# A selective state-space block between two feed-forward halves: another slot table, sums one slot behind the product, and the carried state entered pair by pair

**Trace summary.** How to read it: one execution, slowest core, us unless ns; L and a number is a source line. 1 busy time by engine, 2 the same in 40 slices (tenths; PEclk the granted TensorE clock), 3 DMA queues, 4 the chain that set the end, 5 groups by cost and what they waited for, 6 DMA issues and landing times. The chain is left out here.

```text
span 4776.7 us, 37547 instructions
## 1 busy us (share of the span) xinstructions
PE 3991.7 (84%) x9232; PEld 1700.7 (36%) x9232; DVE 4298.0 (90%) x3568; ACT 2855.6 (60%) x5589; POOL 3521.1 (74%) x3194
## 2 busy tenths in 40 slices
PE   4678797978989798897978989797897978879676
PEld 1233343433334243343434334343343433334232
DVE  3499999899999999989999998989999999999995
ACT  1466666656665666666656666666666666666552
POOL 2286968778686786968778686886868778696784
PEclk8889898989999899998989999898998989999898
DMA  2302012120121212012121211212012120211200
GB/s 57 111 24 98 25 42 91 38 100 27 59 72 42 95 31 100 27 40 91 40 98 31 79 48 47 91 36 98 29 36 96 40 93 31 92 39 40 78 18 13
DMA packets 123337, 279.79 MB, mean 59 GB/s; under 512 B 20576, under 2 KB 20576, under 8 KB 123120
## 3 DMA queue, kind: packets, MB, share of 16 engines
q1 hardware_dynamic: 123120, 277.41, 17.6%
HBM read 242.72 MB, written 34.64 MB: 58 GB/s over the span
## 5 line engine op out<-in xcount | busy, mean ns | idle before, releaser
L491 POOL TENSOR_TENSOR bx<-u,b_all 128x1024 f32<-128x1024 f32 x1024 | 2412.4, 2360 | 709.6 <-DVE hs L1059 684.1
L1059 DVE TENSOR_TENSOR_SCAN hs<-hs,bx 128x1024 f32<-128x1024 f32 x1024 | 2343.1, 2288 | 229.8 <-ACT hs L619 149.8
L784 PE MATMUL ys<-prod,ident 128*128 128x512 f32 x4096 | 2011.7, 632 | 535.7 <-DVE zs L1019 452.7
L784 PEld LDWEIGHTS ys<-prod,ident 128*128 128x128 f32 x4096 | 798.1, 201 | 1608.4 <-issue 951.7
L619 ACT ACTIVATE hs<-dt,neg_a 128x512 f32<-128x512 f32 x2048 | 1331.6, 682 | 33.1 <-ACT states L615 0.2
L1036 DVE TENSOR_TENSOR prod<-hs,c_all 128x1024 f32<-128x1024 f32 x1024 | 1246.5, 1217 | 15.2
L615 ACT ACTIVATE states<-hs 128x2 f32<-128x2 f32 x1022 | 173.8, 170 | 1116.7 <-DVE prod L1036 1113.1
L748 PE MATMUL post_bank<-w_out,zs 128*128 128x512 f32 x1024 | 461.9, 594 | 13.7 <-DVE post_x L921 11.3
L748 PE MATMUL xb<-xnT,w_in 128*128 128x512 f32 x1024 | 464.2, 596 | 5.4 <-ACT zs L682 4.1
L748 PE MATMUL pre_bank<-xnT,w_in 128*128 128x512 f32 x1024 | 460.9, 593 | 2.1 <-ACT zs L682 2.1
L748 PE MATMUL post_bank<-ffn_wT,post_qT 128*128 128x512 f32 x512 | 273.7, 685 | 106.5 <-ACT post_qT L575 106.5
(11 more groups left out here) (120 smaller groups left out, 3524.8 us busy)
## 6 DMA issues: line engine op xcount, KB each, us to landing
w_in<-in_L_attn_W_in SPq DMA_DIRECT2D x256, 256.0 KB, 2.6
b_all<-params_d SPq DMA_DIRECT2D x128, 512.0 KB, 5.3
c_all<-params_d SPq DMA_DIRECT2D x128, 512.0 KB, 5.2
pre_x<-in_L_attn_x SPq DMA_DIRECT2D x64, 256.0 KB, 2.8
skip_d<-pre_l SPq DMA_DIRECT2D x64, 256.0 KB, 2.0
post_x<-skip_d SPq DMA_DIRECT2D x64, 256.0 KB, 2.7
out_dram<-post_x SPq DMA_DIRECT2D x64, 256.0 KB, 2.2
dt_raw<-params_d SPq DMA_DIRECT2D x16, 256.0 KB, 3.4
```

The costliest lines, as they stand in the source:

```text
L491: pool.tensor_tensor(bx[:, (m + 1) % 2, :, :], u[:, k % 2, :].rearrange("p (o t) -> p o t", o=1).to_broadcast((P, 2, BT)), b_all[:, 2 * q: ...
L784: ins = pe.matmul(ys[:, :], ident[:, :], prod[:, pair % PRODS, h, :], start=i + h == 0, stop=i + h == PAIRS)
L1059: dve.tensor_tensor_scan(hs[:, m % RING, :, :].rearrange("p h t -> p (h t)"), hs[:, m % RING, :, :].rearrange("p h t -> p (h t)"), bx[:, m ...
```

**Starting point.**

| what | us |
|---|---|
| median of 3 runs | 4778.19 (4777.85 to 4785.04) |
| the profiled execution, its own time | 4778.5 |
| its span in the trace | 4776.7 |
| VectorE (DVE) busy | 4298.0 (90%) |
| TensorE (PE) busy | 3991.7 (84%), mean granted clock 0.924 |
| GpSimd (POOL) busy | 3521.1 (74%) |
| ScalarE (ACT) busy | 2855.6 (60%) |
| VectorE's scans, 1024 | 2343.1 busy, 229.8 idle before them |
| VectorE's products with C, 1024 | 1246.5 busy, 15.2 idle before them |
| first scan starts, last scan starts | 210.3, 4706.4 |

**Computes.**

```python
x = L0_attn_x                                   # (4, 2048, 512) f32
x = x + 0.5 * ffn(layernorm(x), weight, bias)   # x and weight rounded to an fp6 grid in blocks of 32
x = x + mamba(layernorm(x), ...)
x = x + 0.5 * ffn(layernorm(x), weight, bias)

def mamba(x):                                   # 1024 channels, 16 states each
    xn = rmsnorm(x) * norm_w
    xc, z = split(xn @ W_in)                    # 512 -> 2 x 1024
    xc = silu(causal_conv4(xc) + conv_b)
    dt_raw, B, C = split(xc @ W_x)              # 1 + 16 + 16 columns
    dt = softplus(dt_raw * w_dt + b_dt)
    h_t = exp(dt * A) * h_(t-1) + dt * B * xc   # scan over 2048 steps, per channel and state n
    y = sum over n of h * C
    y = (y + xc * D_param) * silu(z)
    return y @ W_out + x
```

**Change tried.** Slot numbers of the side work are set anew: the work on the next block begins 15 slots ahead of it in place of 11, the 16 input projections spread over slots 24 to 51 in place of 28 to 50, and the second feed-forward half steps 6 slots from tile to tile in place of 8. The sums over n run one slot behind the product in place of two, and the gate moves from the third slot of a channel tile to its second; in the slot after the gate TensorE does its side work ahead of the sums. At a block's first channel tile the state is added to the first column of B pair by pair, each when its own part of B has landed, in place of all at once; the first column itself goes by a small store to memory and a broadcast load in place of a copy on GpSimd. ScalarE's `first_column` is split in two: the decay of the first column comes a slot earlier, and the reset of that column one slot after it was.

```diff
@@ -41,28 +41,28 @@
-AHEAD = -11
+AHEAD = -15
 X_LOAD, X_STATS, X_RSTD, X_QUANT, X_TRANS, X_EVAC, X_FFN, X_RES, X_RSTD2, X_NORM2, X_STORE, X_TRANS2, X_EVAC2 = (
     AHEAD + i for i in (0, 2, 3, 4, 8, 9, 10, 13, 14, 15, 16, 16, 17))
 PRE_STEP = 7
-IN_SLOT = [28, 31, 34, 37, 40, 43, 46, 49, 29, 32, 35, 38, 41, 44, 47, 50]
+IN_SLOT = [24, 28, 31, 35, 38, 42, 45, 49, 26, 30, 33, 37, 40, 44, 47, 51]
 IN_TURN = [sorted(IN_SLOT).index(m) for m in IN_SLOT]
-SILU_SLOT = [38, 38, 38, 47, 47, 47, 53, 53]
-Z_SILU_SLOT = [8, 8, 15, 15, 15, 21, 21, 21]
-PROJ_SLOT = [45, 46, 46, 48, 49, 50, 54, 54]
-W_SLOT = (0, 27)
+SILU_SLOT = [37, 37, 37, 47, 47, 47, 53, 53]
+Z_SILU_SLOT = [6, 6, 6, 12, 12, 12, 20, 20]
+PROJ_SLOT = [38, 39, 41, 48, 49, 50, 54, 54]
+W_SLOT = (0, 23)
 PARAM_SLOT, DT_SLOT = 56, 59
 Y_LOAD, Y_OUT, Y_RES, Y_RSTD, Y_QUANT, Y_TRANS, Y_EVAC, Y_FFN, Y_LAST, Y_STORE = (
-    5, 3, 7, 8, 12, 16, 17, 17, 19, 20)
-POST_STEP = 8
+    4, 3, 5, 6, 7, 12, 13, 13, 14, 15)
+POST_STEP = 6
 OUT_PARTS = 2
 DT_ADD_SLOT, U_SLOT = 61, 62
-SUMS = [(-2,), (-1,), (), (0, 1), (2,), (3,), (4,), (5,)]
-GATE = 2
+SUMS = [(-1,), (), (0, 1), (2,), (3,), (4,), (5,), (6,)]
+GATE = 1
 SHARED = 4
 STATS, MOMENTS, ABSMAX, RSCALE = range(1, 5)
@@ -151,6 +151,7 @@
         params_d = nc.dram_tensor("params_d", [NP, BT], f32, kind="Internal").ap()
+        first_b_d = nc.dram_tensor("first_b_d", [NS, 1], f32, kind="Internal").ap()
         skip_d = nc.dram_tensor("skip_d", [SKIPS, TILES, P, DM], f32, kind="Internal").ap()
@@ -241,7 +242,8 @@
         first_decay_ready = sem("first_decay_ready")
         reset_set = sem("reset_set")
         state_decayed = sem("state_decayed")
-        first_b_kept = sem("first_b_kept")
+        first_b_stored = sem("first_b_stored")
+        first_b_loaded = sem("first_b_loaded")
         state_in_b = sem("state_in_b")
         first_b_scaled = sem("first_b_scaled")
         first_u_set = sem("first_u_set")
@@ -353,10 +355,17 @@
                     for q in range(PAIRS):
                         wait(sp, c_loaded[q], nb * 16)
                         wait(sp, b_loaded[q], nb * 16)
+                    wait(sp, first_b_loaded, nb * 16)
+                    with nc.allow_non_contiguous_dma(reason="one column of sixteen rows"):
+                        sp.dma_start(first_b_d, params[1:1 + NS, 0:1]).then_inc(first_b_stored, 16)
                     sp.dma_start(params_d, params).then_inc(params_stored, 16)
                     wait(sp, params_stored, (nb + 1) * 16)
                     wait(sp, softplus, (nb * CH - 1) * SP_STEPS + 2)
                     sp.dma_start(dt_raw[:, :], params_d[0:1, :].to_broadcast((P, BT))).then_inc(dt_raw_loaded, 16)
+                    wait(sp, first_b_stored, (nb + 1) * 16)
+                    wait(sp, first_b_scaled, nb * CH)
+                    sp.dma_start(first_b[:, :], first_b_d.rearrange("n o -> o n").to_broadcast((P, NS)))\
+                        .then_inc(first_b_loaded, 16)
                 for q in range(PAIRS):
                     if m == PARAM_SLOT + max(q, 1):
                         wait(sp, bx_ready, nb * SLOTS - PAIRS + q + 1)
@@ -460,33 +469,40 @@
                 b, k = divmod(g, CH)
                 u0 = u[:, k % 2, 0:1]
-                if k == 0:
-                    for q in range(PAIRS):
-                        pool.wait_ge(b_loaded[q], (b + 1) * 16)
-                    wait(pool, state_in_b, g)
-                    pool.tensor_scalar(first_b[:, :], b_all[:, :, 0], 1.0, None, ALU.mult).then_inc(first_b_kept, 1)
                 pool.wait_ge(first_decay_ready, g + 1)
                 wait(pool, state_kept, (b - B_SZ) * SLOTS + (k + 1) * PAIRS)
-                wait(pool, state_in_b, g)
+                wait(pool, state_in_b, g + b * (PAIRS - 1) + (PAIRS - 1 if k else 0))
                 pool.tensor_tensor(kept_state[:, :], first_decay[:, :], states[:, b % B_SZ, k * NS:(k + 1) * NS],
                                    ALU.mult).then_inc(state_decayed, 1)
                 pool.wait_ge(u_ready, g + 1)
-                pool.wait_ge(first_b_kept, b + 1)
+                pool.wait_ge(first_b_loaded, (b + 1) * 16)
                 pool.tensor_scalar(scaled_b[:, :], first_b[:, :], u0, None, ALU.mult).then_inc(first_b_scaled, 1)
                 pool.wait_ge(first_b_scaled, g + 1)
                 pool.memset(u0, 1.0).then_inc(first_u_set, 1)
                 pool.wait_ge(state_decayed, g + 1)
-                wait(pool, bx_ready, g * PAIRS)
-                pool.tensor_tensor(b_all[:, :, 0], scaled_b[:, :], kept_state[:, :], ALU.add).then_inc(state_in_b, 1)
+                if k:
+                    wait(pool, bx_ready, g * PAIRS)
+                    pool.tensor_tensor(b_all[:, :, 0], scaled_b[:, :], kept_state[:, :], ALU.add)\
+                        .then_inc(state_in_b, 1)
+
+            def carry_into_pair(b, q):
+
+                pool.wait_ge(b_loaded[q], (b + 1) * 16)
+                pool.tensor_tensor(b_all[:, 2 * q:2 * q + 2, 0], scaled_b[:, 2 * q:2 * q + 2],
+                                   kept_state[:, 2 * q:2 * q + 2], ALU.add).then_inc(state_in_b, 1)
             def next_pair(b, m):
                 k, q = divmod((m + 1) % SLOTS, PAIRS)
                 n2 = b * SLOTS + m + 1
+                g = b * CH + (m + 1) // PAIRS
                 if q == 0:
-                    carry_in(b * CH + (m + 1) // PAIRS)
-                    pool.wait_ge(first_u_set, b * CH + (m + 1) // PAIRS + 1)
-                    pool.wait_ge(state_in_b, b * CH + (m + 1) // PAIRS + 1)
+                    carry_in(g)
+                    pool.wait_ge(first_u_set, g + 1)
+                if k == 0:
+                    carry_into_pair(g // CH, q)
+                if k == 0 or q == 0:
+                    pool.wait_ge(state_in_b, g + 1 + g // CH * (PAIRS - 1) + (PAIRS - 1 if k else q))
                 wait(pool, scanned, n2 - 1)
                 pool.tensor_tensor(bx[:, (m + 1) % 2, :, :],
                                    u[:, k % 2, :].rearrange("p (o t) -> p o t", o=1).to_broadcast((P, 2, BT)),
@@ -626,6 +642,10 @@
                 wait(act, state_decayed, g)
                 act.activation(first_decay[:, :], neg_a[:, k, :], ACT.Exp, scale=dt[:, k % 2, 0:1])\
                     .then_inc(first_decay_ready, 1)
+
+            def reset_column(g):
+
+                k = g % CH
                 act.wait_ge(first_decay_ready, g + 1)
                 act.wait_ge(u_ready, g + 1)
                 act.activation(dt[:, k % 2, 0:1], reset[:, :], ACT.Copy).then_inc(reset_set, 1)
@@ -640,6 +660,7 @@
                 j = tile_starting(m, X_EVAC, PRE_STEP)
                 if j is not None:
                     wait(act, params_stored, nb * 16)
+                    wait(act, first_b_stored, nb * 16)
                     evacuate(pre, nb * TILES + j)
                 j = tile_starting(m, X_NORM2, PRE_STEP)
                 if j is not None:
@@ -697,14 +718,18 @@
             def slot(b, par, m, scan, pre_on, ahead_on, post_on):
                 k, q = divmod(m, PAIRS)
                 if pre_on and m == SLOTS - 1:
-                    first_column((b + 1) * CH)
+                    reset_column((b + 1) * CH)
+                if scan and k < CH - 1 and q == PAIRS - 1:
+                    reset_column(b * CH + k + 1)
                 if scan and m < SLOTS - 1 or pre_on and m == SLOTS - 1:
                     next_decays(b, par, m, scan and (m > 0 or post_on))
                 if scan and k < CH - 1:
                     for step in {1: (1, 2), 2: (3,), 3: (4,)}.get(q, ()):
                         softplus_step(b, k + 1, step)
-                    if q == 6:
+                    if q == 5:
                         first_column(b * CH + k + 1)
+                if pre_on and m == SLOTS - 2:
+                    first_column((b + 1) * CH)
                 if scan and m in Z_SILU_SLOT:
                     for c in range(CH):
                         if m == Z_SILU_SLOT[c]:
@@ -841,13 +866,19 @@
             def slot(b, par, m, scan, pre_on, ahead_on, post_on):
                 k, q = divmod(m, PAIRS)
-                for pair in (k * PAIRS + i for i in SUMS[q]):
-                    if (scan if pair >= 0 else post_on):
-                        add_pair(b, pair)
+                def sums():
+                    for pair in (k * PAIRS + i for i in SUMS[q]):
+                        if (scan if pair >= 0 else post_on):
+                            add_pair(b, pair)
+
+                if q != GATE + 1:
+                    sums()
                 for part in pre_parts(b, par, m, pre_on, ahead_on):
                     pre_part(*part)
                 if post_on:
                     post_part(b - 1, (par - 1) % B_SZ, m)
+                if q == GATE + 1:
+                    sums()
             walk(slot)
```

**After the run.** Run time went up by 5.2%.

The changed kernel takes 5024.95 us (median of 4 runs, 5022.18 to 5028.65) against 4778.02 us in the same comparison: 1.0516 times the time before, 95% interval 1.0498 to 1.0534. It is 247 us slower; about 100 us faster had been forecast.

A forecast was written before the change was run, and what follows sets the result against it. VectorE was taken to bound the kernel; 2.5 + 4.5 = 7 us of stalls a block, times 16, gave 112 us, less about 10, leaving about 100 us saved. Forecast 4675 us, 8 in 10 between 4605 and 4765 us.

The forecast's parts named there:

- The change can give back stalls alone: On VectorE, only idle time before the 1024 scans, 229.8 us in all, can be saved; no VectorE instruction is removed.
- about 10 us off for GpSimd's adds and new collisions: Deduction of about 10 us from the 112 us saving, for GpSimd's eight extra little adds a block and new collisions.
- the compaction of the outer work: With earlier, wider-spaced input projections, expected to remove most of 4.55 us a block of ScalarE's late decays and gate waits.
- 2.5 + 4.5 us of stalls a block: Saving per block: 2.5 us at the block edge plus 4.5 us from late decays and the gate's wait for sums.
- the SiLU stall: VectorE's 2.71 us stall at 2084, ascribed to three SiLUs and their table change on ScalarE, expected to stay.
- the 112 us forecast: Total stall saving before the deduction: 7 us a block times 16.
- The stall at the block edge: 2.52 us where bx waits for all of B and the first columns; pairwise carry and prefetch should remove nearly all.
- The strongest way to the other side: TensorE and GpSimd lose their lead; a new 3 us stall a block gives about 4825 us; slower by over 0.2%: 0.12.
- The start held, as forecast: The kernel's start, before the first scan, was expected hardly to move.
- the tail: The kernel's end, after the last scan starts, was expected hardly to move.

**Why the prediction was wrong.**

**The main cause is that VectorE reads what TensorE writes for the second feed-forward half too few slots behind it: the output projection one slot after its second half is issued, in place of three.** In the changed kernel TensorE issues the halves in slots 3 and 4 and the residual, which reads them, stands in slot 5 (before: slot 7); the last step of the second half stands one slot behind its product in place of two. VectorE then waited 306.5 us before the residual and 153.4 us before the last step, against 21.3 and 22.1 us before. In a kernel with the changed code and the old table of the second half, both reads moved as close as this took the time from 4839.2 to 5052.0 us, with TensorE's slots left as they were. The residual alone (with the norm and rounding that follow it) moved from slot 7 to slot 5 took it to 5046.5 us, 207 us more; 34 us of that kernel's waits are for a load. The reverse, these reads put back in the changed kernel and nothing else, was not run.

**Where the 247 us lie.** With the closer sums, the gate and the pairwise carry, but every slot of the side work as before, the kernel took 4814.2 us, 36 more than before. With the next block's work begun 15 slots ahead and the other SiLU slots for z as well it took 4839.2, another 25. With the new table of the second half, and the earlier projections that go with it, it is the changed kernel: 5025.0, another 186. Put into the kernel before by itself, the table of the second half cost 187 us (4965.8). Its price is thus about the same from either side, though there the last step waits longer than the residual (212.8 and 131.3 us).

**Why one slot is too little.** A slot in which TensorE does a pair of sums and half an output projection takes it 5.15 us; a slot of VectorE with no side work takes 3.46 us. With the sums one slot behind, TensorE can begin slot 3 when the product of slot 2 is done, and needs 2 x 5.15 = 10.3 us for both halves. VectorE reaches the residual of slot 5 after two slots and a scan, 2 x 3.46 + 2.29 = 9.2 us: short by a microsecond even if TensorE is on time. In one block of the changed kernel the four residuals waited 8.39, 5.27, 3.77 and 1.72 us. Before the last of them TensorE was on time and at a granted clock of 1.00: it needed 11.0 us from that product on, VectorE 9.4. In the larger waits TensorE was late or had more to do. Before the 8.39 us it had waited 4.43 us for ScalarE, and its next product ran 3.2 us longer at a granted clock near 0.5; VectorE, with its side steps, took 11.2 us there, so that by this sum it would not have waited for a TensorE on time. Before the 3.77 us a product of the next block's first feed-forward half, 3.60 us, stood between the two halves. In slot 7 the residual comes 16.1 us after the product by the same sum, which leaves nearly 6 us for a late TensorE. With the sums two slots behind again the residual still waited 288.8 us. Since VectorE's queue is in order, each wait holds up the product with C behind it, and what waits for that product: ScalarE stood idle 10.82 us for it in the stretch of the 8.39 us.

**"The change can give back stalls alone", with about 10 us off for GpSimd's adds and new collisions: this step failed.** I counted the compaction of the outer work as a relief for TensorE, and the term for new collisions was far too small: the two reads alone wait 416 us more than before. I never compared, line by line, how far each reader stands behind its writer. The numbers that mattered (residual from slot 7 to 5, last step from 19 to 14 with its product from 17 to 13) stood in the diff.

**The forecast that 2.5 + 4.5 us of stalls a block go and the SiLU stall stays: the stalls went, the time did not.** The scans' idle time fell from 229.8 to 56.1 us and the gate's from 30.5 to 4.5, 200 us together against the 112 us forecast, and even the wait for decays that I had ascribed to the SiLUs went (149.8 to 2.6 us in all). That more went than forecast is not to the forecast's credit, since part of it is no saving: with the reads moved close and nothing else, the wait for decays fell from 161.0 to 89.2 us while the kernel became 213 us slower. How much the earlier input projections would save by themselves was not measured.

**The stall at the block edge was judged rightly, its worth in time was not.** With every slot of the side work as before, the scans' wait for bx fell from 79.1 to 25.9 us, 53 us against the 40 us of 16 x 2.52, and the gate's wait from 30.5 to 10.0 us; yet that kernel was 36 us slower. In it TensorE waited more for products (80.0 to 190.1 us) and less for the gate (452.7 to 252.2), ScalarE more for the input projections (idle time before the evacuation of x: 242.5 to 310.5 us), and the decays came later (149.8 to 202.5 us). That the lost slot of lead is behind these is not shown: the closer sums and the carry were not run apart.

**The strongest way to the other side was not the one that came.** I feared lost lead through the closer sums, and a new stall of 3 us a block on GpSimd. Putting the sums two slots behind again in the changed kernel saved 24 us of 247 (5001.0 us). GpSimd's bx is still waited for in the changed kernel, 51.8 us or about 3 us a block, but that is less than the 79.1 us before. The start held, as forecast (first scan at 210.3, then 206.2 us); the tail did not: from the start of the last scan to the end it grew from 70.3 to 82.6 us.

**What to carry to other kernels.**

In a static schedule over in-order queues, the slots between a writer and its reader are a buffer to be sized in microseconds: sum what the writing engine does from the event that lets it start (its other work in those slots, its catching up, its lower clock), and compare with what the reading engine has to do meanwhile. Before a schedule is made denser, list for each side step the old and the new distance from writer to reader; a stall elsewhere that it removes is worth nothing if the engine that bounds the kernel then stands at the head of its own queue. A wait that disappears while another one grows may only have moved: a run that changes the reader's slot alone can show it.

**What was not expected of the hardware.**

A moment in which TensorE falls idle cost twice here: after waiting 4.43 us for ScalarE it ran the next eight matmuls in 6.76 us at a granted clock between 0.50 and 0.59, against 3.60 us at 1.00, and this just ahead of the work that VectorE was to wait for 8.39 us. With the old table of the second half the same pair came (4.40 us idle, then 6.03 us for the eight), and VectorE, which read two slots later, waited 0.25 us. Over the whole run the mean granted clock was no lower than before (0.929 against 0.924), so the average hides it.
